# A fused two-layer attention kernel on 8 cores: when the second batch's key maxima are asked for, and in which PSUM banks

## The edit

The pieces of the second batch (24 to 47) are asked for from unit 13 on, with unit 14's calls beginning at piece 25, and by a faster rule for some units: the last piece stands at unit 32 in place of 31, the last that the third group needs (piece 35) at unit 20 in place of 19. The pieces of the first batch stay at their units. The bank of a piece is no longer from a ring: a table gives it the bank that was used longest ago of 2, 3 and those of 5 and 6 that hold no sums at that unit. For the second batch that is bank 6 at units 13 and 14, bank 5 at units 16 to 26, and bank 6 again from unit 28 on. Such a piece also waits until the earlier sums are copied out, and the first values of a group wait for the pieces in their bank.

```diff
-SECOND = (14, 18)
-MAXIMA_5 = HW * NC
-MAXIMA_6 = 2 * MAXIMA_5
+SECOND_FROM = 13
+COPIED, FREED = 2, 1
...
+def maxima_at(n):
+
+    def before(n):
+        if n <= SECOND_FROM:
+            return min(FIRST + n + min(2 * n // 3, HU), MAXIMA // B)
+        return min(MAXIMA // B + (n - SECOND_FROM) + min((n - SECOND_FROM) // 2, HU - 2), MAXIMA)
+    return range(before(n), before(n + 1))
+
+def issued_at(n):
+    return next((m for m in range(UNITS) if n in maxima_at(m)), -1)
+
+def values_span(g):
+    steps = [units[-1] + LAG for units in STEPS if units[0] // KT == g]
+    return steps[0], steps[-1]
+
+def idle_group(of, m):
+    for g in range(of % 2, GROUPS + 2, 2):
+        earlier = values_span(g - 2)[1] + COPIED if g >= 2 else -2
+        if m > earlier and (g >= GROUPS or m <= values_span(g)[0] - FREED):
+            return g
+    return None
+
+def assign_banks():
+    table, last = [], {2: -4, 3: -3, 5: -2, 6: -1}
+    for n in range(MAXIMA):
+        m = issued_at(n)
+        usable = [2, 3] + [5 + k for k in range(2) if idle_group(k, m) is not None]
+        bank = min(usable, key=lambda k: last[k])
+        last[bank] = n
+        table.append(bank)
+    return table
...
 def maxima_bank(n):
-    ring = (2, 3, 5, 6) if n < MAXIMA_5 else (2, 3, 6) if n < MAXIMA_6 else (2, 3)
-    return ring[n % len(ring)]
-
-def maxima_at(n):
-    def before(n):
-        return min(FIRST + n + min(2 * n // 3, HU) + sum(n >= k for k in SECOND), MAXIMA)
-    return range(before(n), before(n + 1))
+    return MAXIMA_BANKS[n]
+
+MAXIMA_BANKS = assign_banks()
...
+                if maxima_bank(n) >= 5:
+                    g = idle_group(maxima_bank(n) - 5, issued_at(n))
+                    if g >= 2:
+                        pe.wait_ge(sem("acc_copied"), g - 1)
...
                     if g >= 2:
                         pe.wait_ge(sem("acc_copied"), g - 1)
-                    else:
-                        pe.wait_ge(sem("a_free"), (MAXIMA_5, MAXIMA_6)[g])
+                    in_bank = [n for n in range(MAXIMA) if maxima_bank(n) == 5 + g % 2 and issued_at(n) <= values_span(g)[0]]
+                    pe.wait_ge(sem("a_free"), in_bank[-1] + 1)
```

More of the change, by code:

```diff
@@ L115, in step_of, with maxima_bank @@
     return next(k for k, units in enumerate(STEPS) if n in units)
-def maxima_bank(n):
-    ring = (2, 3, 5, 6) if n < MAXIMA_5 else (2, 3, 6) if n < MAXIMA_6 else (2, 3)
-    return ring[n % len(ring)]
 def maxima_at(n):
     def before(n):
-        return min(FIRST + n + min(2 * n // 3, HU) + sum(n >= k for k in SECOND), MAXIMA)
+        if n <= SECOND_FROM:
+            return min(FIRST + n + min(2 * n // 3, HU), MAXIMA // B)
+        return min(MAXIMA // B + (n - SECOND_FROM) + min((n - SECOND_FROM) // 2, HU - 2), MAXIMA)
     return range(before(n), before(n + 1))
+def issued_at(n):
[18 more added lines that the diff above has]
+    return table
+def maxima_bank(n):
+    return MAXIMA_BANKS[n]
+MAXIMA_BANKS = assign_banks()
 def turn(name):
```

## The computation

```python
# first layer
nx = layer_norm(x); k, v = ctx @ Wk, ctx @ Wv
evidence = softmax(nx @ Wq @ k.T * 128**-0.5) @ v
combined = concat([nx, evidence, anchor])
x1 = x + sigmoid(silu(combined @ gate_w1 + b) @ gate_w2 + b) * (routed_experts(combined) @ out_w + out_b)
# second layer: context and x1 are normed and shifted by cond
q = (ada_ln(x1) @ Wq + bq).reshape(B, 56, 16, 8)
k, v = (ada_ln(ctx) @ Wkv + bkv)          # B, 1500, 16, 8 each
attn = softmax(einsum('bqhd,bkhd->bhqk', q, k) / sqrt(8))
y = x1 + einsum('bhqk,bkhd->bqhd', attn, v) @ Wp + bp
```

## Where the time went without the edit

| | before |
|---|---|
| time, median of 3 runs | 117.62 us (116.54 to 117.76) |
| time of the profiled execution | 117.01 us |
| span of its slowest core, core 1 | 115.1 us, mean TensorE clock 0.924 |
| spans of cores 0 to 7 | 106.4, 115.1, 110.3, 105.5, 107.6, 112.6, 109.5, 112.3 us |
| their clocks | 0.973, 0.924, 0.952, 0.993, 0.974, 0.954, 0.960, 0.940 |
| TensorE's wait at line 617 for `kst<-k_scr` in 60 to 106 us, cores 1, 5, 7, 6 | 3.9, 3.8, 3.9, 2.6 us |
| the same wait, cores 0, 3 | 1.1, 1.1 us |

### One profiled run, no edit

One profiled execution on the slowest core, in us unless ns is written; L12 is line 12 of the kernel. 1 busy time (PEld: TensorE's weight loads), 2 busy tenths in 40 slices (PEclk: granted clock), 3 DMA queues, 4 the chain that ended last, 5 costly groups with the idle time before them and its releaser, 6 DMA issues.

```text
span 115.1 us, 2642 instructions; the slowest of 8 cores (105.5 to 115.1 us)
## 1 busy us (share of the span) xinstructions
PE 99.3 (86%) x1029; PEld 67.8 (59%) x1029; DVE 68.8 (60%) x203; ACT 56.8 (49%) x122; POOL 26.2 (23%) x37
## 2 busy tenths in 40 slices
PE   5983699999999999789969987099999999999932
PEld 2633454789799776665338464056467566767621
DVE  0760944855568249963999979024479989803030
ACT  4301542432035387599847475034255686798800
POOL 8970000298000736104775002000000000000000
PEclk9999656999999999999999999755599999999999
DMA  3599998100000003477889459980000000000000
GB/s 97 76 250 224 239 403 339 40 1 0 0 0 6 0 0 130 150 205 228 235 228 278 149 141 246 235 187 6 0 6 0 0 6 0 0 16 0 6 0 10
DMA packets 5439, 11.91 MB, mean 103 GB/s; under 512 B 1157, under 2 KB 2949, under 8 KB 5428
## 3 DMA queue, kind: packets, MB, share of 16 engines
q1 hardware_dynamic: 5364, 11.65, 36.3%
q10 hardware_dynamic: 64, 0.10, 0.2%
HBM read 9.29 MB, written 2.36 MB: 101 GB/s over the span
## 4 chain that ended last, share of the span: by engine, by line
PE 50%; DMA 20%; SPq 15%; DVE 8%; issue 2%; ACT 2%; DVEq 0%; ACTq 0%
SPq L280 11%; DMA ctxn<-ctx 10%; PE bank L674 10%; PE bank L652 7%; PE bank L617 6%; DMA k_scr<-kpc 6%; DMA kst<-k_scr 5%; PE bank L403 4%; DVE mx L1111 3%; PE bank L440 3%; PE bank L481 2%; PE bank L460 2%; SPq L252 2%; SPq L272 2%; PE bank L694 2%
## 5 line engine op out<-in xcount | busy, mean ns | idle before, releaser
L1111 DVE TENSOR_REDUCE mx<-bank 112x1 f32<-112x500 f32 x48 | 30.2, 671 | 12.4 <-PE bank L617 12.2
L617 PE MATMUL bank<-kst,qblk 96*128 96x500 bf16 x48 | 18.0, 406 | 5.1 <-DMA kst<-k_scr 4.8
L652 PEld LDWEIGHTS bank<-qblk,kst 98*128 98x128 bf16 x192 | 13.8, 103 | 7.4 <-issue 1.9
L652 PE MATMUL bank<-qblk,kst 98*128 98x112 bf16 x192 | 17.9, 222 | 0.3 <-ACT P0T L875 0.2
L875 ACT ACTIVATE pd<-bank 125x448 f32<-125x448 f32 x20 | 10.5, 543 | 12.5 <-PE bank L652 12.4
L410 PE MATMUL bank<-warm 128*128 128x512 bf16 x33 | 10.4, 438 | 1.2 <-DVE warm L952 1.2
L617 PEld LDWEIGHTS bank<-kst,qblk 96*128 96x128 bf16 x48 | 4.5, 101 | 10.2 <-issue 6.2
L875 ACT ACTIVATE P0T<-bank 125x448 f32<-125x448 f32 x15 | 7.7, 543 | 4.4 <-PE bank L652 4.2
L674 PE MATMUL bank<-pd,v 125*32 125x112 f32 x160 | 9.1, 291 | 0.0
L1129 DVE RECIPROCAL rsB<-bank 128x112 f32<-128x112 f32 x4 | 3.4, 852 | 8.1 <-PE bank L685 8.1
L403 PE MATMUL bank<-pa,ctxn 125*128 125x125 f32 x24 | 5.3, 373 | 3.0 <-DMA ctxn<-ctx 3.0
(11 more groups left out here) (201 smaller groups left out, 188.4 us busy)
## 6 DMA issues: line engine op xcount, KB each, us to landing
kst<-k_scr SPq DMA_DIRECT2D x12, 187.5 KB, 4.5
kst<-k_scr SPq DMA_DIRECT2D x12, 140.6 KB, 3.1
k_scr<-kpc SPq DMA_DIRECT2D x6, 250.0 KB, 3.1
ctxn<-ctx SPq DMA_DIRECT2D x2, 672.0 KB
pd<-D SPq DMA_DIRECT2D x1, 963.0 KB, 11.1
k_scr<-kpc SPq DMA_DIRECT2D x6, 125.0 KB, 3.5
pe<-E SPq DMA_DIRECT2D x1, 512.0 KB, 12.5
kst<-k_scr SPq DMA_DIRECT2D x5, 93.8 KB, 2.6
```

Source lines behind the costliest of these rows:

```text
L617: mm(bank[maxima_bank(n)][:, 0:CH], qblk[0:SLOTS, b, w, :], kst[b][0:SLOTS, w, c * CH:(c + 1) * CH], start=True, stop=True).then_inc(sem(" ...
L652: last = mm(scB[n % 2][:, j * W2:(j + 1) * W2], kst[b][0:ROWS, w, t * KP:t * KP + FULL], qblk[0:ROWS, b, w, 0:W2], start=True, stop=True)
L1111: v.tensor_reduce(mx[:, n // NC, n % NC:n % NC + 1], bank[maxima_bank(n)][0:W2, 0:CH], AX.X, ALU.max).then_inc(sem("a_free"), 1)
```

## Forecast, written ahead of the run

The cores whose second batch of keys lands last set the time: spread near 86 us plus 23.8 us behind it gives a 109.6 us span; 1.9 us more makes 111.5, stated as 112.0 us, range 109.3 to 115.6.

## Timing with the edit

Change in run time: -3.6%.

The change took the kernel from 117.69 to 113.09 us (medians of 4 runs each on one chip), a ratio of 0.9639 with a 95% interval of 0.9534 to 0.9744. The profiled execution took 113.7 us, with a span of 111.8 us on its slowest core, again core 1; before it took 117.01 us, with a span of 115.1 us. The spans of cores 0 to 7 are now 108.0, 111.8, 108.6, 105.8, 105.1, 110.6, 109.1 and 106.1 us.

The account below looks back on a forecast made before the run.

Parts of the forecast that it names:

- the order of the work: TensorE, core 1: units 10, 11 and 12, about 3 us, go ahead of piece 24's wait, which shrinks from 3.9 to about 1 us.
- the bound by VectorE: Piece 24 to the third group's spread: 12 reductions of 0.67 us are 8.1 us, with the small work about 10 to 11.
- the part behind the spread: From the spread of the third group's maxima to the span's end: 23.8 us, as on core 3 before.
- the worth of the third bank: Second batch's pieces: the third bank gives little, as VectorE is already 93% busy on core 3 there.
- the clock on core 1: TensorE after the wait at piece 24: no fall expected, as core 3 stayed at 1.00 after waiting 1.1 us.
- its sum: Core 1: piece 24 at about 75.1 us, spread near 86, then 23.8 us: a span of 109.6 in place of 115.1.
- the 86 us that stand in the sum: The rounded time on core 1 at which the spread of the third group's maxima was expected, in place of 91.36 us.

## Looking back

### Why the prediction was right in its time and wrong about what makes it

The prediction was 112.0 us, from 109.3 to 115.6; the time is 113.09 us. The direction and the size came out. Of its steps, the order of the work, the bound by VectorE and the part behind the spread held; the worth of the third bank and the clock on core 1 did not. That the time came within 1.1 us is in part luck: the stretch at full clock was 1.0 us shorter than its sum had it, which hid part of the 2.7 us of low clock that the sum left out.

**The main cause.** On core 1, the slowest before and after, the stretch from the second batch's first key maxima (piece 24) to the spread of the third group's maxima starts when the fetch of the second batch's keys lands, which the change does not move. The change takes work that needs none of these keys out of the stretch and makes it shorter: at full clock 9.7 us in place of 12.5, and on core 1, where the clock was low in both kernels, 12.4 us in place of 16.3. These 3.9 us less, with 0.3 us of a later fetch and 0.3 us behind the spread against them, are the whole of the 3.3 us by which core 1's span fell. It needs both halves of the change. With the new places and the old two banks the stretch took 11.4 us; with the third bank and the old places it took 11.9 us. In the time, in the compared runs on one chip, the whole change took 110.64 to 112.05 us, the new places with the old banks 113.14 and 113.91, and the kernel before 112.86 to 114.52. The bank alone gave a median of 115.68 us against 115.14 on another chip, with runs from 112.74 to 116.39; these are too few to tell the two apart. So it is shown for the stretch that both halves are needed, and for the time, by few runs, that the places need the bank.

**The step that held: the order.** It said that units 10 to 12, about 3 us of work, would run in the wait. On core 1 TensorE came to the wait 2.7 us later (73.9 against 71.2 us), and the wait fell from 3.9 to 1.5 us, while piece 24 could start at 75.4 us, nearly as before (75.1). The 1 us that was forecast for the wait is close to that. The part behind the spread was taken as 23.8 us and measured 24.0.

**The step that held: VectorE bounds the stretch.** It was sized at 10 to 11 us from twelve reductions and the small work between them; the 109.6 us of the span less 23.8 us put its end at 85.8 us, 10.7 us after 75.1 (with the 86 us that stand in the sum it would be 109.8). Seven of eight cores of the first trace kept full clock there and took 9.7 us, and the chain of waits read on one of them is VectorE's from the second piece on.

**The step that failed: "the third bank gives little: VectorE is already 93% busy".** The 93% is VectorE's busy share in 4 us of the old order (3.73 of 4.00); over the whole stretch it was 83% (10.44 of 12.53), as two windows of core 3 of the kernel before show (length, busy us of TensorE, its weight loads, VectorE, ScalarE and GpSimd, granted clock, DMA share, GB/s):

```profile
69.19:81.72 12.53, 12.34 (x207) 8.08 (x208) 10.44 (x21) 7.17 (x14) 0.00 (x0) 1.00 0.29 67
74.00:78.00 4.00, 3.91 (x61) 2.48 (x60) 3.73 (x7) 2.27 (x5) 0.00 (x0) 1.00 0.02 4
```

And the old order spreads the twelve pieces of the third group over ten units, two of them with two pieces. The new order puts the same twelve into eight units, four of them with two. With two banks TensorE can't run ahead of VectorE: with the new places and the old banks, on one core, it waited 1.7 us and its weight loads 2.5 us for VectorE to empty a bank, against 0.2 and 0.8 us with the whole change; VectorE then waited for TensorE in turn, and the stretch was 1.7 us longer. VectorE was the bound, as the sum assumed, only with the third bank. The sum was thus right for the whole change, with the credit given to one half. Had the change kept two banks, the same reasoning would have forecast about 112 us for a kernel that shows no gain on one chip and 1% on another.

**The step that failed: no fall of the clock on core 1.** It was argued from a core that had waited 1.1 us at full clock. Core 1 waited 1.5 us and ran at 0.50 (1.2 GHz) in 78 to 82 us: its stretch took 12.4 us and not 9.7. Against the 10.7 us of the forecast this makes 1.7 us of the 2.2 us by which the span of 111.8 us missed the 109.6 that was forecast; the rest is 0.3 us of a later fetch and 0.2 us behind the spread. Before, the clock cost core 1 3.8 us (16.3 against 12.5 at full clock), now 2.7 us, so of the 3.9 us that the stretch lost there, 2.8 us are its shorter work and 1.1 us the smaller loss to the clock. That the low clock here comes from the idle TensorE was shown by filling the wait of the kernel before with matmuls on constants: on two cores that would have been idle for about 5.1 and 4.2 us the clock stayed full and the stretch was 12.5 us. The Trainium skill says the same on its page "TensorE: Matmul & The Clock Gate", section "Loop structure matters more than you think": a long wait for a DMA lets the array go cold, while matmuls that follow on keep it warm. The traces here agree in kind for this wait: the clock was 0.50 after the seven waits of 2.64 to 4.7 us, in the kernel before and with the bank alone, and stayed full after all shorter ones, one of 2.57 us among them, but for the one of 1.5 us on core 1.

**How much of the time it is.** The medians differ by 4.6 us, the two profiled executions by 3.3 us, and on another chip the medians of the compared runs by 1.9 us, so the size varies more than the mechanism. The time is that of the slowest of eight cores, and other cores are slow for other reasons. With the wait taken away altogether, by letting the second batch use the first batch's keys, the old order still took 113.34 us against 115.14; its slowest core, core 4, was behind before the second pass began, with its first maxima spread at 62.6 us where six others had theirs between 55.8 and 58.4. That was the clock again, but without a wait: it was 0.50 from 32 to 44 us with TensorE busy all the time, and the same twelve matmuls took 2.83 us there and 1.52 us on core 5. A core that never waits gains next to nothing from the change: from the second group's spread to the end of the span it took 35.3 us before and takes 35.7 us now (to the third group's spread 11.5 and 11.7 us), against some 0.3 us that the fourth bank for the first batch's pieces saves ahead of it.

Left open: why core 1 lost its clock after a wait of 1.5 us when core 6 kept it after 1.3 us in the same execution and a core of the kernel with the bank alone after 2.57 us, and why the clock of a busy TensorE was low from 32 to 44 us. Whether a slower pace of the pieces would do with two banks was not tried.

### What to carry to other kernels

When an engine with a fixed order waits for a transfer, put work that does not need the transfer ahead of the wait; but the work that was put off then comes in a denser burst, so count the buffers between producer and consumer again for the new pace. A consumer's busy share read from the old order says nothing of the buffers that the new order needs. And take the gain from the slowest cores: what a core that does not wait pays (here 0.4 us behind the second group's spread) limits the change as much as what the waiting one saves.

### What the runs showed of the hardware

Filling the wait with 16 matmuls on constants kept the clock at 1.00 but put 3.6 us into the order of every core. Where the keys landed later still, this cost nothing; a core that was late already had the 3.6 us in its way and ended last, at 117.0 us. The median of the runs was 115.63 against 115.14 us, so no gain was seen.

The cost of the fallen clock over this one stretch, against 12.5 us at full clock, was between 1.9 and 3.8 us on the cores that had waited 2.6 us or more in the kernel before: from half the wait to about its length. One core in the trace after lost 2.7 us in this way from a wait of only 1.5 us.

A low clock did not always follow a wait. With the fetch wait taken away, one core ran at 0.50 from 32 to 44 us after TensorE had been busy for 3.92 of the 4 us from 24 to 28, and that alone put it some 6 us behind. In the eight traces of this case four cores had their first spread of maxima at 60.9 us or later, and these are the four whose clock was 0.50 from 32 to 40 us; on the other cores the spread came by 59.3 us.
